# A four-layer graph attention stack: the last pass of each layer split by destination tiles

**Profile.** The page is one execution under the profiler, slowest core; times in us unless marked ns, Lnnn a source line. Parts: engine busy times, 40 slices in busy tenths (PEclk is TensorE's granted clock), DMA queues, the critical chain, the costliest instruction groups (busy, mean ns, idle before and its releaser), DMA issues. The chain is left out here.

```text
span 792.9 us, 16516 instructions
## 1 busy us (share of the span) xinstructions
PE 762.8 (96%) x6606; PEld 744.7 (94%) x6606; DVE 635.8 (80%) x1077; ACT 322.7 (41%) x847; POOL 16.1 (2%) x35
## 2 busy tenths in 40 slices
PE   8899899999999999999999999999899989998995
PEld 7699899999999999999999999998799879987995
DVE  4896879797797787967979779776698569966994
ACT  5876551452342543434146234245510352135112
POOL 3000000000000000000000000000000000000000
PEclk9999999999999999999999999999999999999999
DMA  9793000000000000000000000000000000000000
GB/s 299 252 380 134 28 28 1 26 0 26 26 0 26 26 0 26 0 26 26 0 26 0 26 26 0 0 1 1 1 2 1 1 1 2 1 1 0 0 26 26
DMA packets 13852, 29.31 MB, mean 37 GB/s; under 512 B 1280, under 2 KB 7552, under 8 KB 13824
## 3 DMA queue, kind: packets, MB, share of 16 engines
q1 hardware_dynamic: 11136, 20.00, 7.4%
q0 software_dynamic: 2688, 8.92, 3.1%
HBM read 27.80 MB, written 1.11 MB: 36 GB/s over the span
## 5 line engine op out<-in xcount | busy, mean ns | idle before, releaser
L365 PE MATMUL acc<-V,probs 128*128 128x129 f32 x5632 | 639.9, 275 | 7.2 <-DVE probs L863 4.9
L365 PEld LDWEIGHTS acc<-V,probs 128*128 128x128 f32 x5632 | 634.8, 192 | 12.7 <-DVE probs L863 5.7
L863 DVE SCALAR_TENSOR_TENSOR probs<-rho,t_now,adjT 128x1024 f32<-128x1024 f32 x336 | 409.3, 1277 | 17.3 <-PE acc L365 11.5
L614 ACT ACTIVATE hpT<-rows 32x256 f32<-32x256 f32 x240 | 99.4, 414 | 76.2 <-DVE rows L900 73.5
L599 ACT ACTIVATE fill<-mean_now,empty 128x128 f32<-128x128 f32 x160 | 48.9, 394 | 88.0 <-DVE den L876 87.9
L908 DVE TENSOR_TENSOR X<-X,side 128x512 f32<-128x512 f32 x32 | 22.0, 688 | 69.4 <-PE side L389 69.4
L606 ACT ACTIVATE rows<-rows 128x512 f32<-128x512 f32 x44 | 27.7, 630 | 73.2 <-DVE rows L885 48.3
L885 DVE SCALAR_TENSOR_TENSOR rows<-acc,den,fill 128x128 f32<-128x128 f32 x160 | 43.9, 344 | 10.8 <-ACT fill L599 10.1
L550 ACT ACTIVATE V<-v_now 128x4 f32<-128x4 f32 x28 | 5.8, 209 | 80.6 <-PE side L300 80.6
L479 ACT ACTIVATE adjT<-stage 128x1024 bf16<-128x1024 int32 x32 | 33.1, 1053 | 7.6 <-DMA stage<-in_adj_t_dram 7.3
L389 PE MATMUL side<-Wout,hpT 128*128 (+1 forms) x256 | 31.4, 276 | 3.2 <-ACT hpT L614 3.0
(11 more groups left out here) (142 smaller groups left out, 299.7 us busy)
## 6 DMA issues: line engine op xcount, KB each, us to landing
stage<-in_adj_t_dram SPq DMA_DIRECT2D x32, 512.0 KB, 6.5
rho<-rho_dram POOLq DMA_DIRECT2D x15, 512.0 KB, 3.8
X<-in_x_dram SPq DMA_DIRECT2D x2, 512.0 KB, 4.6
out_dram<-X SPq DMA_DIRECT2D x2, 512.0 KB, 3.2
W0t<-in_W_t_dram SPq DMA_DIRECT2D x1, 512.0 KB, 5.1
W<-in_L_gnn_W_heads_dram SPq DMA_DIRECT2D x1, 512.0 KB, 6.4
Wout<-in_L_gnn_W_out_dram POOLq DMA_DIRECT2D x1, 512.0 KB, 9.5
WL<-in_L_gnn_W_dram POOLq DMA_DIRECT2D x2, 64.0 KB, 5.5
```

The source lines that it names most:

```text
L365: last = nc.tensor.matmul(group(c, k), probs[:, j % RING, k * P:(k + 1) * P], V[:, j, :], start=(j == 0 and k % PER_BANK == 0), stop=(j == ...
L614: last = nc.scalar.activation(hpT[b:b + Q, :, a:a + Q], rows[a:a + Q, 1, :, b:b + Q], ACT.Copy)
L863: nc.vector.scalar_tensor_tensor(probs[:, j % RING, :], rho[:, c * CH:(c + 1) * CH], t_now[:, j:j + 1], adjT[:, j, c * CH:(c + 1) * CH], A ...
```

**Old kernel.**

- time, median of 3 runs: 793.73 us (792.8 to 796.76)
- profiled execution, its time: 794.59 us
- its span in the trace: 792.9 us
- TensorE (PE) busy in the span: 762.8 us, 96%
- VectorE (DVE) busy: 635.8 us, 80%
- ScalarE (ACT) busy: 322.7 us, 41%
- sums over probabilities (L365), PE busy: 639.9 us
- dummy products (L321), PE busy: 26.4 us
- mean granted clock of TensorE: 0.994

**Reference program.**

```python
h = jnp.maximum(_layernorm(x, axis=-1), 0.0)
x = x + gat8(h, adj) @ W_out + b_out      # layer 0: 8 heads, elu on every head's result
# layers 1, 2, 3: one head each
h = jnp.maximum(_layernorm(x, axis=-1), 0.0)
Wh = h @ W
s1, s2 = Wh @ a1, Wh @ a2
e = leaky_relu(s1[:, None] + s2[None, :], 0.2)
att = softmax(where(adj > 0, e, NEG), axis=1)
x = x + f(att @ Wh)                        # f is gelu, elu, elu
```

**Modification.** In the last head of layer 0 and in layers 1 to 3, the second half is no longer one unit: it is summed in two passes over the 16 source tiles, first for six destination tiles (p = 1) and then for two (p = 2). The first half stays p = 0. Each pass has its own denominators, division, nonlinearity, addition to X, layernorm and transposes. Transposes and products of the next layer's first half are issued inside the stream of sums of pass 1, and two products for its score rows inside pass 2. V of the next layer goes to a second buffer (in the space of the adjacency's staging tiles). For the first half ScalarE takes the nonlinearity straight from PSUM with the reciprocal denominator as its scale; the fill for rows without neighbours is added to X beforehand. The inverse root of the layernorm is taken by ScalarE (Ln, Exp) and refined with one step on VectorE, except in the layer whose nonlinearity is GELU, which keeps the iteration of three steps. A layer's first probability tile is made in two halves of 512 columns. The two looped layers are unrolled. The last output store is split in three.

```diff
-    WARM = 20
-    WARM_FIRST = 28
     WARM_START = (20, 2)
+    WARM = (6, 4, 4, 4, 8)
...
+    PARTS = (((0, 4), (4, 4)), ((0, 4), (4, 2)), ((6, 2),))
+    FIRST, CHUNKS = (0, 2, 4), 5
+    NORM_DVE = ((0, 0), (2, 1), (1,))
...
+        V_odd = stage[:, :, :].rearrange("p s c -> p (s c)")[:, 0:NT * VW].bitcast(fp32).rearrange("p (t w) -> p t w", t=NT)
+        V_of = [V, V_odd]
...
+            def late_unit(n, p, asides):
+
+                c, v = half_of(p), V_of[n % 2]
+                for j in range(NT):
+                    if j == 0 and n == 0 and p == 1:
+                        pe.wait_ge(rows_ready, 4 * H - 3)
+                    if p == 0 and j in (0, 1, 4, 8, 12):
+                        pe.wait_ge(late_v_ready, 5 * (n - 1) + (0, 1, 4, 8, 12).index(j) + 1)
+                    if p == 0 and j == 0:
+                        pe.wait_ge(late_half, n)
+                    else:
+                        pe.wait_ge(probs_ready, tile_no(n, p, j) + 1)
+                    for i, k in enumerate(groups(p)):
+                        if p == 0 and j == 0 and k == NK // 2:
+                            pe.wait_ge(probs_ready, tile_no(n, p, j) + 1)
+                        last = nc.tensor.matmul(group(c, k), slot_of(n, p, j)[:, i * P:(i + 1) * P], v[:, j, :],
+                                                start=(j == 0 and k % PER_BANK == 0), stop=(j == NT - 1),
+                                                skip_group_check=True)
+                        if k == groups(p)[-1]:
+                            last.then_inc(summed, 1)
+                        if i == len(groups(p)) // 2 - 1 and (j, 0) in asides:
+                            asides[(j, 0)]()
+                    if (j, 1) in asides:
+                        asides[(j, 1)]()
...
+            def late_wh(n, p, i):
+
+                first, count = PARTS[p][i]
+                pe.wait_ge(hT_ready, chunk_no(n, p, i))
+                if n == 1:
+                    pe.wait_ge(waL_ready, 1)
+                c = half_of(p)
+                for k in range(first, first + count):
+                    t = c * NK + k
+                    last = nc.tensor.matmul(group(c, k), hT[:, t * P:(t + 1) * P], WL[:, n - 1, :], start=True, stop=True)
+                if i == len(PARTS[p]) - 1:
+                    last.then_inc(late_wh_psum, 1)
...
-            wa1 = wa_now[:, 0:1].to_broadcast([P, P])
-            pe.wait_ge(x_added, 4 * H - 1)
-            transpose_normed(1, 0)
-            early_scores(1, wa1, WL[:, 0, :])
-            pe.wait_ge(s1_copied, 2)
-            side_free(2 * H - 1, H - 1)
-            transpose_last_rows(2 * H - 1)
-            out_projection(2 * H - 1, Wout[:, H - 1, :])
-            pe.wait_ge(wh_copied, 1)
-            keep_warm(WARM_FIRST, idle)
-            late_scores(1, wa1, WL[:, 0, :])
-            unit(U1, 0, H, later=1)
-            unit(U1 + 1, 1, H)
-            transpose_normed(2, 0)
-            with pe.Fori(0, 2) as l:
-                w = head_of(WL, l + 1)
-                early_scores(l + 2, wa1, w)
-                pe.wait_ge(wh_copied, 2 * l + 3)
-                keep_warm(WARM, idle)
-                late_scores(l + 2, wa1, w)
-                unit(2 * l + U2, 0, l + (H + 1), ((7, lambda: mean_rows(l + 2, w[:, 0:D], 1, r_ready, l * 4 + 14)),),
-                     later=l + 2)
-                unit(2 * l + (U2 + 1), 1, l + (H + 1))
-                pe.wait_ge(meanw_ready, l + 2)
-                transpose_normed(l + 3, 0)
...
+            def scores_of_half(n, j):
+
+                return {(j, 0): lambda: late_wh(n, 0, 0), (j, 1): lambda: late_wh(n, 0, 1)}
+
+            def rows_of_half(n):
+
+                return {(1, 1): lambda: late_s1(n, 0, hT_ready, chunk_no(n, 0, 0)),
+                        (3, 1): lambda: late_s1(n, 1, hT_ready, chunk_no(n, 0, 1))}
+
+            def rest_of_scores(n):
+
+                pe.wait_ge(wh_kept, n)
+                keep_warm(WARM[0], warm_bank)
+                if n == 1:
+                    project_rows(1, 0)
+                    project_rows(1, 1)
+                    keep_warm(WARM[1], warm_bank)
+                    transpose_rows(2, 0, wh_kept, 1)
+                    transpose_normed(1, 1, 0, x_written, chunk_no(1, 1, 0))
+                    project_rows(2, 0)
+                    transpose_normed(1, 1, 1, x_written, chunk_no(1, 1, 1))
+                else:
+                    transpose_normed(n, 1, 0, s1_kept, 2 * n - 1)
+                    transpose_normed(n, 1, 1, s1_kept, 2 * n)
+                keep_warm(WARM[2], warm_bank)
+                late_wh(n, 1, 0)
+                late_wh(n, 1, 1)
+                late_s1(n, 2, hT_ready, chunk_no(n, 1, 0))
+                keep_warm(WARM[3], warm_bank)
+                transpose_normed(n, 2, 0, x_written, chunk_no(n, 2, 0))
+                late_wh(n, 2, 0)
+                late_s1(n, 3, hT_ready, chunk_no(n, 2, 0))
+                spread_late_max(n)
+                keep_warm(WARM[4], warm_bank)
+
+            late_unit(0, 1, {(0, 1): later_vectors,
+                             (4, 1): lambda: transpose_rows(0, 0, waL_ready, 1),
+                             (5, 1): lambda: transpose_rows(0, 1, x_added, 4 * H - 3),
+                             (6, 1): lambda: project_rows(0, 0),
+                             (7, 0): lambda: project_rows(0, 1),
+                             (13, 0): lambda: transpose_normed(1, 0, 0, x_written, chunk_no(1, 0, 0)),
+                             (14, 1): lambda: transpose_normed(1, 0, 1, x_written, chunk_no(1, 0, 1)),
+                             **scores_of_half(1, 15)})
+            late_unit(0, 2, {**rows_of_half(1),
+                             (12, 1): lambda: transpose_rows(1, 0, s1_kept, 1),
+                             (15, 1): lambda: transpose_rows(1, 1, s1_kept, 2)})
+            for n in range(1, 4):
+                rest_of_scores(n)
+                late_unit(n, 0, {} if n == 1 else
+                          {(7, 1): lambda: mean_rows(n, WL[:, n - 1, 0:D], 1, late_r_ready, 4 * n)})
+                if n < 3:
+                    bank_free = (late_r_ready, 4 * n) if n == 1 else (meanw_ready, n)
+                    late_unit(n, 1, {(13, 0): lambda: transpose_normed(n + 1, 0, 0, *bank_free),
+                                     (14, 0): lambda: transpose_normed(n + 1, 0, 1, late_r_ready, 4 * n),
+                                     **scores_of_half(n + 1, 15)})
+                    late_unit(n, 2, rows_of_half(n + 1))
+                else:
+                    late_unit(n, 1, {})
+                    late_unit(n, 2, {})
...
+            def nonlinear_late(n, p):
+
+                c = half_of(p)
+                act.wait_ge(late_rden, stage_no(n, p))
+                act.wait_ge(x_written, chunk_no(n, p, 0) - 1)
+                for first, count in PARTS[p]:
+                    for k in range(first, first + count):
+                        scale = late_den[:, c, 2, k:k + 1]
+                        last = nc.scalar.activation(rows[:, 1, k, :], group(c, k)[:, 0:D], ACT.Gelu if n == 2 else ACT.Exp,
+                                                    scale=scale)
+                        if n > 2:
+                            last = nc.scalar.activation(rows[:, 0, k, :], group(c, k)[:, 0:D], ACT.Relu, scale=scale)
+                    last.then_inc(late_exp, 1)
...
+            def late_inverse_root(n, p):
+
+                t0, t1 = tiles_of(p)[0], tiles_of(p)[-1] + 1
+                number = p + 1 if n == 1 else p + 4
+                act.wait_ge(late_var, stage_no(n, p))
+                nc.scalar.activation(nwt[:, 2, t0:t1], mv[:, t0:t1, 1], ACT.Ln, bias=eps_col[:, 0:1]).then_inc(late_log, 1)
+                act.wait_ge(late_log, number)
+                nc.scalar.activation(nwt[:, 0, t0:t1], nwt[:, 2, t0:t1], ACT.Exp, scale=-0.5).then_inc(late_root, 1)
...
+            def late_factors(n):
+
+                act.wait_ge(late_d_ready, n)
+                nc.scalar.activation(t_now[:, :], late_d[:, :], ACT.Exp, scale=1 - ALPHA).then_inc(late_t_ready, 1)
+                nc.scalar.activation(v_now[:, :], late_d[:, :], ACT.Exp, scale=ALPHA).then_inc(late_vexp_ready, 1)
+                late_rho(n, 0)
+                act.wait_ge(late_vexp_ready, n)
+                nc.scalar.activation(V_of[n % 2][:, :, D], v_now[:, :], ACT.Copy)
+                scale_late_v(n, 0, 1)
+                late_rho(n, 1)
+                scale_late_v(n, 1, 4)
+                scale_late_v(n, 4, 8)
+                scale_late_v(n, 8, 12)
+                scale_late_v(n, 12, 16)
+                late_rho(n, 2)
+                late_rho(n, 3)
...
+            for n in range(1, 4):
+                take_scores(n, 1)
+                take_scores(n, 2)
+                late_center(n)
+                exponent_rows(n, 0)
+                exponent_rows(n, 1)
+                tiles(n, 0, 0, 3)
+                if n > 1:
+                    mean(n, n)
+                tiles(n, 0, 3, 5)
```

(289 more changed lines are left out.)

483 lines of the change are left out of this document (241 added, 242 removed).

**Effect.** New time over old: 0.9969, so close to no change.

The changed kernel takes 793.59 us (median of 20 runs, 791.07 to 797.23) against 796.41 us for the kernel before (20 runs on the same chips, 792.80 to 801.09). The ratio is 0.9969 with a 95% interval of 0.9956 to 0.9982: faster by 0.3%, about 2.5 us, where 9 us were forecast. (The forecast of 784 us started from 793.73 us, the median of three runs; with 20 runs the kernel before takes 2.7 us more than that.) The profiled execution took 793.97 us, with a span of 792.3 us; that of before had 792.9 us.

The account below looks back on a forecast made before the run. TensorE sets the pace inside a layer and waits for the second half's chain between layers. Boundary gains of 1.5, 1.5 and 2.6 us plus the end's 9.3 to 6.5 make about 9 us, so 785; predicted 784 us, 774 to 793.

Parts of the forecast that it names:

- The work put into the stream of sums: Next layer's first-half transposes, products and score rows, moved into the sums, cost TensorE 5 us a boundary, 2 more after layer 0.
- The boundary after layer 2: From layer 2's last sum to the next first sum: falls from 20.6 to about 13 us, net gain 2.6 us.
- 5 were estimated: From last sum to transposes in a boundary: 11.4 us for eight tiles shrinks to 5 us with two tiles left.
- the forecast had 8.6: From the transposes to the next first sum: 9.2 us loses only about 0.6 us, to the halved first tile.
- The boundary after layer 0: From layer 0's last sum to the next first sum: falls from 25.5 to about 17 us, net gain 1.5 us.
- The boundary after layer 1: From layer 1's last sum to the next first sum: falls from 19.5 to about 13 us, net gain 1.5 us.
- the long inverse root and the table load: After layer 1: GELU keeps the long root and a table load stands in ScalarE's order; boundary still about 13 us.
- The end: After the last layer: two tiles to finish and a smaller last store cut 9.3 to some 6.5 us.
- its four terms: Net gains of 1.5, 1.5 and 2.6 us at the three boundaries, plus the end's fall; together about 9 us.
- Its 1.1 us of transposes: Transposes of the next layer's first half in the stream of sums: 1.1 us of the 5 us a boundary.
- The way to a slower kernel: Work put into passes 1 and 2 comes late, stopping TensorE's stream 3 to 4 us a layer: 800 us; slower, chance 0.11.
- mostly dummy products or products hidden under VectorE's chain: What TensorE's work was said to be in the boundaries after layers 0, 1 and 2, about 25.5, 19.5 and 20.6 us.

**Why the prediction was wrong.**

The change was forecast to give 9 us and gave about 2.5 us by the ratio of 0.9969 (medians 793.59 and 796.41 us). The main cause of the shortfall is TensorE's clock, with an order on ScalarE beside it. In the boundaries after layers 0 and 1 (a boundary runs from a layer's last sum to the next layer's first) the change leaves TensorE idle for about 4 us each, where it had run dummy products; the granted clock fell from 1.00 to 0.50, and the work that stands between the layers ran at half rate. With 16 dummy products put into each of the two gaps, and nothing else changed, the clock stayed at 1.00 and the kernel took 789.78 us against 796.95 us for the kernel before (0.9923).

Point by point:

- The work put into the stream of sums would cost TensorE in full, 5 us a layer and 7 us in layer 0. About right for layers 1 and 2, which grew by 4.6 and 4.5 us (62.0 against 57.4, 62.2 against 57.7 us); 2 us too much for layer 0, whose last unit grew by 5.0 us.
- The boundary after layer 2 would fall from 20.6 to 13 us. It took 13.6 us, but by luck, as two errors cancel: the transposes began 3.0 us after the last sum where 5 were estimated, and from the transposes to the next sum it took 10.6 us where the forecast had 8.6. In those 10.6 us the last two tiles' transposes come 4.8 us after the other six's, behind 0.9 us of dummy products that fill no wait; no run left these out.
- The boundary after layer 0 would fall from 25.5 to 17 us. Wrong, 22.25 us. Of the difference 2.8 us are the clock's: with the gap filled it took 19.5 us. The other 2.5 us lie in the chain: with the gap filled, the transposes still began 8.4 us after the last sum, and from there to the next sum it took 11.05 us. What sets these two parts was not tested.
- The boundary after layer 1 would fall from 19.5 to 13 us. Wrong, 17.5 us. The prediction named the long inverse root and the table load there, but not that the six tiles' GELU stood on ScalarE behind two copies that wait for TensorE. With GELU put ahead of them the boundary took 13.8 us and the kernel 789.18 us (0.9920): 2.2 us for the order, 1.5 us for the clock, which no longer fell once the gap was 1.9 us. The other 0.8 us stay open.
- The end would fall from 9.3 to 6.5 us. The way was right, the size too small: from the last sum to the end of the span it took 4.5 us.
- The sum: its four terms of 1.5, 1.5, 2.6 and 2.8 us make 8.4 us, not 9. Its 1.1 us of transposes stand beside a row that shows 1.25 us.
- The way to a slower kernel was to be a stalled stream of sums. That didn't come: in the boundaries, not in the stream, TensorE waited.

The step that failed stands at the start of the prediction: it called TensorE's work between the layers "mostly dummy products or products hidden under VectorE's chain" and so treated it as free to lose, with no term for the clock. The dummy products were doing work. With them taken out of the kernel before, it took 803.34 us against 796.95 us (1.0097), and the clock fell to 0.50 in all three boundaries. The change moved the first half's products out of the boundaries and set the dummy products anew: of 32 and 24 a boundary, 28 and 20 had stood ahead of the wait for normalised rows; of the 26 after layer 0 and 22 after the others, 10 and 6 do now.

The Trainium skill, page "TensorE: Matmul & The Clock Gate", section "Part 1: The HAM clock gate (the "warmup" mystery)", says that the array's clock is throttled by default and released by activity, and lists a state at half rate and one at full rate. This case's traces agree: most windows of 2 us show 0.50 or 1.00, and those of 0.95, 0.84 and 0.71 lie where the clock fell or came back. The section "HAM oscillation — how this bites in real kernels" of that page of the Trainium skill tells of a loop whose waits let the clock drop again in each turn. Here there is no such loop, but two idle times of 4.0 and 4.1 us let the clock drop once each, and one of 1.6 us didn't.

The clock's 2.8 and 1.5 us and the order's 2.2 us are together 6.5 us. That this equals what the forecast of 9 us missed is chance: in the two profiles the three boundaries took 10.3 us more than forecast, 3.8 us of it in the chains beside the clock and the order, while the cheaper stream and the shorter end gave 4.8 us more than forecast. With the gaps filled and the GELU put ahead the kernel took 788.71 us (0.9899), although the dummy products, too many for the shorter gap, then held it up by 1.5 us after layer 1.

**What to carry to other kernels.**

Before work is moved away from a place where TensorE waits, look at the granted clock in windows of a few us there: products that fill a wait may be what keeps the real ones behind it at full rate, and when the wait gets shorter or moves, the filling has to be sized and placed anew, neither leaving the gap nor outlasting it. When a pass is split so that its tail overlaps, check in each engine's order of instructions that the nonlinearity of the first part doesn't stand behind a copy that waits for another engine; here one such order cost 2.2 us where the whole split gained 2.0 us at that boundary.

**What the runs showed of the hardware.**

The clock didn't come back as soon as TensorE worked again. In the changed kernel, after layer 0, work resumed at 560.8 us and the windows showed 0.50 until 566 us, then 0.84 and 1.00; after layer 1, work resumed at 642.1 us, the window from 642 to 644 showed 0.50 and the next one 0.71. So an idle time of 4 us cost more in one place (2.8 us) than in another (1.5 us). While the clock was at 0.50 the six transposes took 1.51 us against 0.85 us at 1.00, and a block of 12 products, most of it at 0.50, 2.2 us against 1.34 us.
